# An attention stage whose five engine orders are laid out anew

**Profiler page.** How to read it: one execution, slowest core, us unless ns; L and a number is a source line. 1 busy time by engine, 2 the same in 40 slices (tenths; PEclk the granted TensorE clock), 3 DMA queues, 4 the chain that set the end, 5 groups by cost and what they waited for, 6 DMA issues and landing times. The chain is left out here.

```text
span 1925.4 us, 32995 instructions
## 1 busy us (share of the span) xinstructions
PE 1559.1 (81%) x8884; PEld 1164.6 (60%) x8885; DVE 928.3 (48%) x3025; ACT 848.7 (44%) x1716; POOL 1184.9 (62%) x1351
## 2 busy tenths in 40 slices
PE   5379979999999488978888789647896999999970
PEld 4368768887888334434343444435785888878860
DVE  5374333333333237856666577828533333333332
ACT  2223355665555243544263354323223665656540
POOL 0047759988899445645446356400775898898970
PEclk9689989999999798988788789768998999999995
DMA  8646534444444601020210201124463444444447
GB/s 223 128 138 195 183 84 78 78 76 76 77 78 79 146 7 38 12 77 12 66 47 29 76 11 33 45 82 165 138 214 123 69 77 78 76 79 76 79 66 261
DMA packets 158363, 176.94 MB, mean 92 GB/s; under 512 B 25092, under 2 KB 134756, under 8 KB 158308
## 3 DMA queue, kind: packets, MB, share of 16 engines
q0 software_dynamic: 49152, 58.96, 18.8%
q1 hardware_dynamic: 73110, 75.77, 13.0%
q10 hardware_dynamic: 36048, 41.58, 6.9%
HBM read 99.92 MB, written 76.34 MB: 92 GB/s over the span
## 5 line engine op out<-in xcount | busy, mean ns | idle before, releaser
L985 PE MATMUL m_eph<-m_exT,m_ew1s 128*128 128x128 f32 x3584 | 445.9, 278 | 0.0
L985 PEld LDWEIGHTS m_eph<-m_exT,m_ew1s 128*128 128x128 f32 x3584 | 420.1, 193 | 4.7 <-issue 0.2
L858 POOL DMA_INDIRECT sum_scratch<-m_ey,m_esidx x224 | 355.7, 1588 | 42.7 <-issue 39.3
L942 DVE SCALAR_TENSOR_TENSOR m_eaT<-m_eph,m_ew1s,m_ege 128x128 f32<-128x128 f32 x448 | 136.6, 347 | 484.3 <-ACT m_ege L900 484.3
L467 POOL DMA_INDIRECT rows_scratch<-m_rows,m_pos x192 | 193.5, 1008 | 156.5 <-DVE m_rows L562 98.6
L900 ACT ACTIVATE m_ege<-m_eph,m_ew1s 128x128 f32<-128x128 f32 x448 | 139.9, 363 | 280.5 <-PE m_eph L985 280.4
L847 POOL DMA_INDIRECT m_exn<-xn_scratch,m_egidx x224 | 223.9, 999 | 59.6 <-issue 30.5
L1246 POOL TENSOR_TENSOR t_P<-t_S,t_rT 128x512 f32<-128x512 f32 x128 | 155.9, 1220 | 140.0 <-DVE t_S L1326 139.9
L889 ACT ACTIVATE m_ew1s<-m_w 128x1028 f32 x224 | 237.0, 1058 | 1.9
L741 PE MATMUL m_ph<-m_xTs,m_ws1s 128*128 128x512 f32 x768 | 192.0, 408 | 49.2 <-DVE m_xTs L591 26.4
L996 PE MATMUL m_epy<-m_w,m_eaT 128*128 x896 | 230.7, 380 | 0.0
(11 more groups left out here) (217 smaller groups left out, 2196.1 us busy)
## 6 DMA issues: line engine op xcount, KB each, us to landing
m_w<-in_fc_wT ACTq DMA_DIRECT2D x30, 512.0 KB, 5.4
m_xT<-xnT_scratch SPq DMA_DIRECT2D x16, 512.0 KB, 5.3
sum_scratch<-m_xr ACTq DMA_DIRECT2D x16, 512.0 KB, 7.3
sum_scratch<-zero ACTq DMA_DIRECT2D x16, 512.0 KB
t_part<-sum_scratch SPq DMA_DIRECT2D x16, 512.0 KB, 5.7
f_part<-sum_scratch SPq DMA_DIRECT2D x16, 512.0 KB, 5.1
m_w<-in_fc_wT SPq DMA_DIRECT2D x30, 256.0 KB, 5.2
a_x<-in_x SPq DMA_DIRECT2D x8, 512.0 KB, 3.9
```

What stands on the lines that cost most here:

```text
L858: pool.indirect_dma_start(out=sums_dram[q % 2][:, :], out_offset=bass.IndirectOffsetOnAxis(ap=sidx[q][:, 0:1], axis=0), in_=y[q][:, :], in ...
L985: last = pe.matmul(ph[q % 2][:, f, :], w1s[q][:, k * 2 * F + f * P:k * 2 * F + (f + 1) * P], xT[q % 2][:, k, :], start=k == 0, stop=k == K ...
```

**Timings so far.**

| quantity | value |
|---|---|
| time, median of 3 (lowest, highest) | 1933.48 us (1930.14, 1935.19) |
| the profiled execution: its time, its span | 1927.07 us, 1925.4 us |
| busy over the span: PE, DVE, ACT, POOL | 81%, 48%, 44%, 62% |
| attention: first scan of the first chunk starts | 708.6 us |
| attention: the same point of successive chunks lies apart by | 78.4 us |
| granted TensorE clock, 100 to 500 us (first experts) | 0.97 |
| granted TensorE clock, 645 to 707 us (start of the attention) | 0.74 |

**Computes.**

```python
shifted = jnp.pad(x, ((0, 0), (1, 0), (0, 0)))[:, :T]
delta = shifted - x
low = jnp.tanh((x + delta * mu_x) @ W_x1).reshape(B, T, 5, PROJ_LR)
mus = jnp.einsum('blnr,dnr->blnd', low, W_x2) + x_bias
xr, xw, xk, xv, xg = [x + delta * mus[:, :, i] for i in range(5)]
r, k, v, g = (xr @ W_r), (xk @ W_k), (xv @ W_v), xg @ W_g     # reshaped to heads
w = -jnp.exp(jnp.tanh(xw @ W_w1) @ W_w2 + b_w2)
def step(S, inp):
    r_t, k_t, v_t, w_t = inp
    o_t = jnp.einsum('bhk,bhkv->bhv', r_t, S) + jnp.einsum('bhk,hk,bhk,bhv->bhv', r_t, u, k_t, v_t)
    S = jnp.exp(w_t)[..., None] * S + k_t[..., :, None] * v_t[..., None, :]
    return (S, o_t)
...
o = ((o - mean) * jax.lax.rsqrt(var + EPS)).reshape(B, T, VAL_DIM)
o = (o * gn_w + gn_b) * (g * jax.nn.sigmoid(g))
return o @ W_o
```

**Change tried.** The lists of all five engines are written anew as a straight sequence of pieces for each of fifteen steps, without the hardware loop that ran the steady turns before; work of up to five chunks is under way in one step. The two areas `psX` and `psM` become one area `psA` of four banks, and each piece names its banks and waits for whichever piece read them last. The token-shifted input of the low-rank projection, before by two weight matrices (`wx1` and `wx1d`, eight matmuls), is now made by ScalarE (`damp`) and VectorE (`shifted`) as `xx`, with four matmuls. The copies of the bonus sums and the logits out of PSUM move from VectorE to ScalarE; the routing input has a tile `nT` of its own; `mix` has one semaphore per half. Sixteen `spread` and `recur` pieces per chunk, two banks for them, and all other arithmetic stay.

```diff
-                wx1d = t("wx1d", [P, KD, 5 * LR])
...
+                xx = t("xx", [P, KD, C])
...
-                psX = ps("t_psX", [P, KD, C], scope=sc)
-                psX_tok = psX[:, :, :].rearrange("p a (b d) -> p (a b) d", d=D)
-                psX_narrow = psX[:, 0, :].rearrange("p (i e) -> p i e", e=P)
+                psA = ps("t_psA", [P, 4, C], scope=sc)
                 psO = ps("t_psO", [P, KD, C], scope=sc)
-                psM = ps("t_psM", [P, KD, C], scope=sc)
-                psM_narrow = psM[:, 1, :].rearrange("p (i e) -> p i e", e=P)
                 psV = [ps(f"t_psV{q}", [P, C], scope=sc) for q in range(2)]
+                def whole(b):
+                    return psA[:, b:b + 2, :]
+                def by_tok(b):
+                    return whole(b).rearrange("p a (b d) -> p (a b) d", d=D)
+                def narrow(b):
+                    return psA[:, b, :].rearrange("p (i e) -> p i e", e=P)
 
                 def tok(ap):
...
+                steps = range(-4, NC + 3)
...
-                def iterations(eng, body, ch=None, per_turn=0):
-
-
-                    for it in (-1, 0, 1):
-                        body(it, it % 2, True, True, it >= 0, it >= 1, False)
-                    with eng.Fori(1, NC // 2 - 1) as h, ExitStack() as counted:
-                        if ch:
-                            counted.enter_context(ch.turns(h - 1, NC // 2 - 2, per_turn))
-                        for q in range(2):
-                            body(2 * h + q, q, True, True, True, True, True)
-                    for it in (NC - 2, NC - 1, NC, NC + 1):
-                        body(it, it % 2, False, it < NC - 1, it < NC, it <= NC, True)
+                def do(f, n, *piece):
+                    if 0 <= n < NC:
+                        f(n, *piece)
...
+                    def shift(n):
+                        dve.wait_ge(S["yT"], n + 1)
+                        after(dve, S["dm"], n)
+                        dve.tensor_tensor(dl[:, :, :], yT[:, :, 0:C], yT[:, :, 1:C + 1], ALU.subtract).then_inc(S["dl"], 1)
+                    def shifted(n):
+                        dve.wait_ge(S["dm"], n + 1)
+                        dve.tensor_tensor(xx[:, :, :], xx[:, :, :], yT[:, :, 1:C + 1], ALU.add).then_inc(S["xx"], 1)
...
+                    def mix(n, i, k):
+                        if i == 0:
+                            dve.wait_ge(S["dl"], n + 1)
+                        dve.wait_ge(S[("mu0", "mu1")[k]], 5 * n + i + 1)
+                        after(dve, S[("xi0", "xi1")[k]], 5 * n + i)
+                        at = ((1, 3), (2, 1), (0, 3), (3, 2), (2, 2))[i][k]
+                        dve.scalar_tensor_tensor(tm[:, k, :], psA[:, at, :], xb[:, k, order[i]:order[i] + 1],
+                                                 dl[:, k, :], ALU.add, ALU.mult).then_inc(S[("tm0", "tm1")[k]], 1)
...
+                    def body(it):
+                        do(recur, it - 1, 1)
+                        do(shifted, it)
+                        do(moments_2, it - 3)
+                        do(recur, it - 1, 2)
+                        do(carry, it - 1, 3)
+                        do(recur, it - 1, 3)
+                        do(scale_2, it - 3)
+                        do(recur, it - 1, 4)
+                        do(carry, it, 0)
+                        do(collect, it - 2)
+                        do(mix, it, 0, 0)
+                        do(recur, it - 1, 5)
+                        do(mix, it, 0, 1)
+                        do(recur, it - 1, 6)
+                        do(mix, it, 1, 0)
+                        do(recur, it - 1, 7)
+                        do(mix, it, 1, 1)
+                        do(mix, it, 2, 0)
+                        do(recur, it - 1, 8)
+                        do(variance, it - 2)
+                        do(mix, it, 2, 1)
...
+                        do(recur, it, 0)
+                        do(shift, it + 1)
+                        do(residual, it - 2)
                     dve.wait_ge(S["w"], 16 * 16)
...
+                    def damp(n):
+                        act.wait_ge(S["dl"], n + 1)
+                        after(act, S["low"], n)
+                        if n == 0:
+                            act.wait_ge(S["w"], 16 * 16)
+                        for k in range(KD):
+                            last = act.activation(xx[:, k, :], dl[:, k, :], ACT.Copy, scale=mu[:, k:k + 1])
+                        last.then_inc(S["dm"], 1)
...
+                    def low_rank(n):
+                        pe.wait_ge(S["xx"], n + 1)
+                        if n >= 3:
+                            pe.wait_ge(S["x2"], n - 2)
+                        elif n >= 1:
+                            pe.wait_ge(S["tm0"], 5 * n)
+                        if n >= 3:
+                            pe.wait_ge(S["x2"], n - 2)
+                        elif n >= 1:
+                            pe.wait_ge(S["ew"], n)
+                        project(psA[:, 2, :], lambda k: wx1[:, k, 0:P], lambda k: xx[:, k, :])
+                        project(psA[0:LR, 2 + 1, :], lambda k: wx1[:, k, P:P + LR],
+                                lambda k: xx[:, k, :]).then_inc(S["low"], 1)
...
+                    def mus(n, i, k):
+                        if i == 0:
+                            pe.wait_ge(S["lowT"], n + 1)
+                        at = ((1, 3), (2, 1), (0, 3), (3, 2), (2, 2))[i][k]
+                        if (i, k) == (0, 0):
+                            if n >= 4:
+                                pe.wait_ge(S["lgs"], n - 3)
+                            elif n >= 1:
+                                pe.wait_ge(S["sg"], n)
+                            else:
+                                pe.wait_ge(S["yT"], n + 1)
+                        if (i, k) == (0, 1):
+                            if n >= 2:
+                                pe.wait_ge(S["oadd"], n - 1)
+                            else:
+                                pe.wait_ge(S["lowT"], n + 1)
...
+                    def spread(n, v):
+                        pe.wait_ge(S["rep"], 16 * n + v + 1)
+                        after(pe, S["S"], 16 * n + v - 1)
+                        for i in range(TC):
+                            last = pe.transpose(psV[v % 2][:, i * P:(i + 1) * P], rep[v % 4][:, i, :], ident[:, :])
+                        last.then_inc(S["spread"], 1)
...
+                    def body(it):
+                        do(turn_n, it - 3)
+                        do(mus, it, 1, 0)
+                        do(spread, it - 1, 7)
+                        do(mus, it, 1, 1)
+                        do(mus, it, 2, 1)
+                        do(mus, it, 2, 0)
+                        do(spread, it - 1, 8)
+                        do(receptance, it)
+                        do(spread, it - 1, 9)
+                        do(bonus_sum, it - 1)
+                        do(key, it)
+                        do(spread, it - 1, 10)
+                        do(mus, it, 3, 1)
+                        do(mus, it, 3, 0)
+                        do(spread, it - 1, 11)
+                        do(value, it)
+                        do(spread, it - 1, 12)
+                        do(head_sums, it - 1, 1)
+                        do(mus, it, 4, 1)
+                        do(spread, it - 1, 13)
+                        do(decay_1, it)
+                        do(turn_o, it - 2)
+                        do(spread, it - 1, 14)
+                        do(mus, it, 4, 0)
+                        do(decay_2, it)
+                        do(spread, it - 1, 15)
+                        do(turn_y, it + 1)
+                        do(head_sums, it - 1, 2)
+                        do(spread, it, 0)
+                        do(output, it - 2)
+                        do(spread, it, 1)
+                        do(gate_x, it)
+                        do(spread, it, 2)
+                        do(head_sums, it - 1, 3)
+                        do(spread, it, 3)
+                        do(low_rank, it + 1)
+                        do(spread, it, 4)
+                        do(route, it - 3)
+                        do(turn_sums, it - 1)
+                        do(mus, it + 1, 0, 0)
+                        do(spread, it, 5)
+                        do(head_sums, it, 0)
+                        do(mus, it + 1, 0, 1)
+                        do(spread, it, 6)
+                    for it in steps:
+                        body(it)
```

More of the change, by code:

```diff
@@ L1155, in _ @@
                             (uk[:, :], u.rearrange("h k -> (h k)").unsqueeze(1)))
-                        for n, (dst, src) in enumerate(loads):
-                            if n == 0:
-                                load(0)
+                        for q in range(2):
+                            sp.dma_start(parts[q][:, :, :], sum_v[q][:, chunk(0), :]).then_inc(S["l_sum"], 16)
+                        for dst, src in loads:
                             sp.dma_start(dst, src).then_inc(S["w"], 16)
```

(269 more changed lines are left out.)

602 lines of the change are left out of this document (262 added, 340 removed), and 2 rows, old and new, of the table names.

**Effect.** Change in run time: -8.3%.

The changed kernel took 1775.22 us (median of 4, 1772.88 to 1777.37), the kernel before 1934.34 us beside it: the ratio is 0.9175, 95% interval [0.9148, 0.9202], 159 us less. The profiled executions show the same: their spans are 1925.4 and 1774.1 us.

A forecast was written before the change was run, and what follows sets the result against it. The prediction took waits in fixed lists on top of PE's work to set the attention turn; turns of about 65 us, 13.4 us less over 6.2 turns, save 83 us, giving likeliest 1850 us, range 1805 to 1910.

The forecast's parts named there:

- Four banks and small pieces between two `spread`s take away VectorE's waits for PE: Attention turns: VectorE's waits for `spread` (73.9 us in all), mixing matmuls (38.7) and output projection (33.0) were the target.
- A floor of 61.8 us, PE's work at the clock of then (0.83), and so turns of about 65 us: Steady attention turn: PE's 64.2 us less 2.4 saved, less at clock 0.97; turns expected 13 to 14 us shorter.
- Four matmuls of 0.6 us saved on PE, 2.4 us per turn: Low-rank projection with the shifted input: four PE matmuls of 0.6 us fall away per turn, 2.4 us.
- VectorE at some 51 us: Attention turn: VectorE, busy 49.9 us before, takes on about 1.2 us for the shifted input.
- A gain in 6.2 turns, filling and emptying as before: Steady stretch of about 490 us: 6.2 turns x 13.4 = 83 us gained; filling and emptying the pipeline set unchanged.
- The other side, a ring of waits through the four banks with turns of 82 us: Shared banks: one late piece stops all engines; some 10 us more fill, about 1965 us; chance of slower 0.13.

**Why the prediction was right and wrong.**

The main cause of the measured 159 us is the order, and PE's clock with it. In the old lists engines stood for one another at fixed places, above all GpSimd for a load that SyncE held behind three stores; PE then stood too, was granted half its clock (0.50) afterwards, and the rest of the turn ran late. Moving that one load ahead in the old kernel took a steady turn from 78.5 to 65.7 us and the time down by 50 us (ratio 0.973). Giving the output projection another PSUM area as well brought 59.75 us (ratio 0.959). The change has 53.0 us, and PE waits in neither place; GpSimd stands 2.5 us per turn for the load, where it stood 13.7.

- **Four banks and small pieces between two `spread`s take away VectorE's waits for PE: right.** They were 145 us between 690 and 1240 us before. In the steady turns none is left; outside of them some 27 us are, half of it for the last two output projections (13.2 us). Giving a single shared area relief, on top of the load, was worth 5.9 us per turn; the four banks were not tried alone.
- **A floor of 61.8 us, PE's work at the clock of then (0.83), and so turns of about 65 us: the step that failed.** The turn is 53.0 us, PE's work in it about 50 at a clock of 0.97. The forecast took the clock of 0.83 as given and named the higher one only as "less if", without counting it; counted, 61.8 x 0.83 / 0.97 would have been an estimate of 53 us. For 0.83 was the mean of stretches at 1.00 and 0.50, and each stretch at 0.50 in the old turn came after one in which PE stood 2.5, 3.8 or 5.9 us. With the waits went most of the low stretches. Not all: three of the four new turns keep a short one, one of them after 38 us in which PE was busy throughout, and its cause is open. With the waits left in and PE's two longest holes filled by idle matmuls, the clock of a turn was 0.95 to 1.00 and the turn 69.1 us, so the clock alone was worth about 9.4 us of a turn in the old order. The Trainium skill, in "TensorE: Matmul & The Clock Gate", section "Part 1: The HAM clock gate", says that the throttled state is the default and that activity releases it. The trace agrees as to the holes: the clock was 1.00 until PE stood 5.89 us, then 0.50, and 1.00 again after some 12 us of work.
- **Four matmuls of 0.6 us saved on PE, 2.4 us per turn: too small.** The row counts 28 instructions of 599 ns for seven chunks, which is four per chunk and row, eight for the four matmuls; the busy times of the two rows, 13.3 and 13.1 us, give 3.8 us per chunk. Putting the eight matmuls back into the changed kernel raised PE's work to some 54 us and the turn to 55.4 us, so the saving is worth 2.4 us of a turn's 25.5. In the old order the same saving was a loss: 81.9 us per turn, ratio 1.0125, since PE then stood 5.24 us for the new tile.
- **VectorE at some 51 us: about right, and it is now the bound.** It is busy 52 of 53 us; the shifted input costs it 1.5 us instead of the 1.2 forecast. One further reduction of 1.2 us per chunk lengthened the turn by 1.4 us.
- **A gain in 6.2 turns, filling and emptying as before: wrong in both, and they cancel.** 6.2 x 25.5 = 158 us is near the measured 159 by luck. There are four steady turns (102 us) and about 25 us each in the first and last stretches, which the forecast had set equal to before. With the load moved alone, four turns made up the whole gain (4 x 12.8 = 51 us, measured 50).
- **The other side, a ring of waits through the four banks with turns of 82 us: not seen.** VectorE has no wait in the four turns.

What stays open is the step from 59.75 to 53.0 us. About 2.4 us of it is the shifted input, by the run in the new order. The rest is the other moved pieces together. VectorE's waits for `spread`, of which 27.8 us were left in four turns with load and area relieved, may be the main part; no run parts these.

**What to carry to other kernels.**

Follow a wait back through the lists before sizing a change: here a load behind three stores made GpSimd stand, then PE, then VectorE, and two lines moved gave a third of what the whole new layout gave. Do not take a mean clock as a property of the stage: cut a turn into windows, and price PE's work at the clock that it has when it does not stand. Work saved on one engine is worth something only where the order lets the saved time be used.

**What the runs showed of the hardware.**

Idle work paid: eight added matmuls per turn made the steady turn 9.4 us shorter on average in the profiled execution, since the pieces behind the holes took 1.98 instead of 3.78 us. The granted clock followed PE's holes closely but not in full: a hole of 2.5 us brought half clock in some turns and not in others, and once the clock fell to 0.50 after 38 us in which PE was busy throughout. On VectorE, operations on two SBUF tiles were slower in the steady turns of the changed kernel: the difference of the shifted rows took 1.20 us before and 1.47 us after on average, the scaling of the normed output 1.22 and 1.99 us, while the scan stayed at 1.28 us. The order of starts goes with it. The scaling took 1.22 us where GpSimd's operation began just behind it (957.81 and 957.94 us, before), and 1.85 or 1.98 us where one was already under way, in the old kernel (801.31 us, GpSimd from 800.99) as in the new (1005.73 us, GpSimd from 1005.37). No run tried this.
